# Moving vector work between heads and ahead of the expert gate in an eight-core cross-attention and mixture kernel

## The chip, the cores and the metric

The kernel runs on all eight cores of one Trainium2 chip, one tile of 128 query rows on each core, with no exchange between cores. The metric is the device time of the slowest core in microseconds (us). A core has TensorE (PE, matrix products), VectorE (DVE), ScalarE (ACT), GpSimd (POOL, used here only at the start) and SyncE (SP, which issues every transfer).

## The reference, cut to what matters

```python
x = x + fake_quant_matmul(layernorm(x), ctx)              # layer 0 "attention"
x = x + lora_moe_ffn(layernorm(x), ...)                   # layer 0 mixture, 8 experts
# layer 1 attention: 32 heads of 128, 8 key/value groups of 4 heads, 1024 context rows
q = rmsnorm(layernorm(x) @ q_proj.T); k = rmsnorm(ctx @ k_proj.T); v = ctx @ v_proj.T
attn = softmax(q @ k.T / sqrt(128) + mask)
x = x + (attn @ v) @ o_proj.T
# layer 1 mixture: 64 experts of rank 8, the best 16 of them
h = layernorm(x)
q = h @ Wq.T                      # 16 columns
scores = q @ keys.T               # 64 columns
gate = softmax over the top 16 of scores, 0 elsewhere
z = h @ A.T                       # 512 columns = 64 experts x 8
x = x + ((z * gate) @ B.T) * 2
```

## The kernel before

Products are made to near fp32 accuracy from fp16 halves. Each fp32 operand is split into a high half (ScalarE, function `high` for weights) and a low half (VectorE, function `low`, line L655: 128x1024 elements). Each product is three passes: high x high, high x low, low x high (`PASSES`).

Weights come from HBM in pieces of 128x1024 fp32 (512 KB) through a ring of five staging buffers. `SPLITS` is the order of all pieces; SP's queue loads piece q when piece q-5 has had its low half made (`load_w`). Since the counters `w_hi` and `w_lo` count pieces, ScalarE and VectorE must take them in just this order. Which piece is split with which head is a table written by hand, `SPLIT_WITH`.

The attention loop runs over 32 heads t = 0 to 31; group g = t // 4, place in the group i = t % 4. All engines have their program in this order, and each engine executes in order:

- TensorE, head t: scores of head t+3 (L1167, 6 matmuls), turns the probabilities of head t (L1182, 8 transposes in two halves), then 12 matmuls: for i = 0, 1 the weighted values of group g-1 (`weigh`, L1196); for i = 2, 3 the two halves of that group's output product (`share`, through `product`, L1045). Between them, up to head 5, stand the last query and key tiles (L1090) with their transposes (L1101).
- VectorE, head t: `invert` (L869) and for one head in four `divide` (L874); for i = 2 `value_low` (L879), the low half of the group's values; `share_add` (L886), which adds a share to the residual `xa`; `add_mask` of head t+3 (L861); the low half of the turned probabilities (L924, twice); then the weights' low halves (L655). In heads 2 to 4 there is also the norm of a late tile (`unit`, L732 to L736) and `turned_low` (L715, L718).
- ScalarE, head t: `exp` of head t+2 (L566), `value_high` (L574), `divide` (L579), the high halves of the turned probabilities (L616, twice), then weights' high halves (L480).

Both the values of a group and the second half of a share use bank 2. `weigh(g, 0)` therefore waits until the second share of group g-1 has been added:

```python
if g:
    pe.wait_ge(share_used, added(g - 1, 1))
```

`share(0, 0)`, at head 6, waits for `o_lo`, the end of `value_low(0)`, and for all four pieces of the first output weight O0. `score(t)` waits for the mask of head t-1 up to head 12, and of head t-2 after that.

After head 31 come the last group's values, its shares, the layer norm (L958, L961), its transposes (L1059) and the router. TensorE makes the router's product (L1283, `rq_pass`, 8 matmuls for each half of the rows' columns and each pass), a first part of z (L1290, `z_pass`), the scores (L1308), and the rest of z. VectorE takes the top 16 (L998 to L1011), adds a share (L886), forms the gate (L1014), its sum's reciprocal and scale (L1016, L1017), scales the gate (L1018) and multiplies z by it (L1022). Then TensorE turns the gated z (L1315), ScalarE and VectorE split it (L646, L1027), and TensorE makes the output (L1045) which L1033 adds to `xa` in three pieces.

Of the kernel before, what the change touches and what calls it, by code (L numbers as in the profile page):

```python
# [9 lines left out]
ALU = mybir.AluOpType  # L10
# [62 lines left out]
ITEMS += [(f"O{g}", W_O + g, 2 if g % 2 else 0) for g in range(NG)] + [("A", W_A, 3), ("B", W_B, 4)]  # L73
A_WITH = {19: 0, 23: 1, 27: 2, 29: 3}
A_ITEM = len(ITEMS) - 2
FIRST, A_PIECES, SPLITS = {}, [], []
for n, (name, _, _) in enumerate(ITEMS):
    FIRST[name] = len(SPLITS)
    if name != "A":
        for c in range(2 if name == "S" else PIECES):  # L80
            SPLITS.append((n, c))
            if name[0] == "O" and HG * int(name[1]) + c in A_WITH:
                A_PIECES.append(len(SPLITS))
                SPLITS.append((A_ITEM, A_WITH[HG * int(name[1]) + c]))
RING_W = 5
# [10 lines left out]
SPLIT_WITH = {0: (56, 57)}  # L96
O_WITH = (3, 3, 4, 5, 6, 7, 8, 9, 10, 11, 11, 12, 13, 14, 15, 15)
FIRST_O = [name for name, _, _ in ITEMS].index("O0")
for g in range(NG):
    for c in range(PIECES):  # L100
        t = O_WITH[HG * g + c] if g < 4 else HG * g + c
        SPLIT_WITH[t] = SPLIT_WITH.get(t, ()) + (SPLITS.index((FIRST_O + g, c)),)
        if t in A_WITH:
            SPLIT_WITH[t] += (A_PIECES[A_WITH[t]],)
SPLIT_WITH[NH - 2] += SPLIT_WITH[NH - 1]
SPLIT_WITH[NH - 1] = (FIRST["B"], FIRST["B"] + 1)
TILES = NH
# [51 lines left out]
def build(nc, x, ctx_kn, ctx_t, mask, quant, wblk, wra, lora_b, bias, normw, wqr, keys_t, out):  # L159
    with ExitStack() as mem:  # L160
# [219 lines left out]
        def x_half(n):  # L380
            return xa[:, n * W512:(n + 1) * W512]
# [13 lines left out]
        with nc.Block() as block:  # L395
# [74 lines left out]
            def _(act):  # L470
# [130 lines left out]
                for t in range(TILES):  # L601
# [22 lines left out]
                    for q in SPLIT_WITH.get(t, ()):  # L624
                        high(q)
                high(FIRST["B"] + 2)
                value_high(NG - 1, 1)
                high(FIRST["B"] + 3)

# [20 lines left out]
            def _(dve):  # L650
# [252 lines left out]
                for t in range(TILES):  # L903
# [5 lines left out]
                    if i == 2 and g >= 1:  # L909
                        value_low(g - 1)  # L910
                    if i == 0 and g >= 2:
                        share_add(g - 2, 1)
                    if i == 3 and (g - 1, 0) in ADDED:
# [19 lines left out]
                    if t in LATE_TURNED:  # L933
                        turned_low(LATE_TURNED[t])
                    for q in SPLIT_WITH.get(t, ()):
                        low(q)
                share_add(NG - 2, 1)
# [5 lines left out]

                dve.wait_ge(w_hi, FIRST["B"])
                link(nc.vector.tensor_scalar(w_mean[0][:, :], w_sum[:, :], 1.0 / D, None, ALU.mult))
# [6 lines left out]
                link(nc.vector.tensor_scalar(first_eps, first, first, LN_EPS, ALU.mult, ALU.mult))  # L952
                low(FIRST["B"] + 2)

# [30 lines left out]
                def chain_wait():  # L985
# [25 lines left out]
                link(nc.vector.match_replace(rep2b, m16[:, 1, :], rep2a, -BIG))  # L1011
                share_add(NG - 1, 0)
                dve.wait_ge(exp2_done, 1)
                link(nc.vector.scalar_tensor_tensor(gt, rep2b, -BIG, ex2, ALU.is_equal, ALU.mult,  # L1014
                                                    accum_out=sc2[:, 1:2]))
                link(nc.vector.reciprocal(sc2[:, 2:3], sc2[:, 1:2]))  # L1016
                link(nc.vector.tensor_scalar(sc2[:, 3:4], sc2[:, 2:3], gain, SCALING_TWO * IWSC, ALU.mult, ALU.mult))  # L1017
                link(nc.vector.tensor_scalar(gt, gt, sc2[:, 3:4], None, ALU.mult))  # L1018
                for half in range(2):
                    experts, cols = slice(half * NX // 2, (half + 1) * NX // 2), slice(half * BOT // 2, (half + 1) * BOT // 2)  # L1020
                    dve.wait_ge(z_done, half + 1)
                    nc.vector.tensor_tensor(zg[:, cols].rearrange("p (e r) -> p e r", r=XR),  # L1022
                                            z_bank[half][:, cols].rearrange("p (e r) -> p e r", r=XR),
                                            gt[:, experts].unsqueeze(2).broadcast_to([P, NX // 2, XR]), ALU.mult)\
                        .then_inc(zg_done, 1)
                    dve.wait_ge(z_hi, half + 1)
                    nc.vector.tensor_tensor(zt_half(1, half), zt_turned(half), zt_half(0, half), ALU.subtract)\  # L1027
                        .then_inc(z_lo, 1)
                share_add(NG - 1, 1)
                for i, (n, cols) in enumerate(LAST_PIECES):  # L1030
                    dve.wait_ge(share_used, added(NG - 1, n))
                    dve.wait_ge(y_done, i + 1)
                    nc.vector.scalar_tensor_tensor(x_half(n)[:, cols], y_piece(n, cols), IWSC, x_half(n)[:, cols],  # L1033
                                                   ALU.mult, ALU.add).then_inc(y_added, 1)
# [4 lines left out]
            def _(pe):  # L1039
# [350 lines left out]
```

## Time and profile before

| | |
|---|---|
| median of 3 runs | 425.88 us (425.74 to 425.88) |
| the profiled execution, its time | 425.63 us |
| span of the slowest core in it | 423.9 us (all cores 422.2 to 423.9) |
| PE busy | 416.7 us |
| DVE busy | 354.2 us |
| ACT busy | 272.1 us |
| time outside the span | 1.7 us |

The span runs from the first to the last instruction of a core. Where an engine is idle just before a group of instructions, the timeline gives the idle time in square brackets with the instruction that ended it. Matmuls are pipelined and their ends are modelled: a matmul's row lasts longer than the step to the next one. A short wait of TensorE is therefore found by the steps from start to start, not by the idle time.

### The profile page before, as it was taken

How to read it: one execution, taken by the hardware profiler on the slowest of the kernel's cores; microseconds unless marked ns; L12 is line 12 of the kernel's file. 1: busy time of each engine (PE TensorE's matmuls, PEld its weight loads, DVE VectorE, ACT ScalarE, POOL GpSimd, SP SyncE). 2: the span in 40 equal slices, each digit the busy share in tenths (PEclk: the TensorE clock that was granted, in tenths of full speed). 3: DMA queues.
4: the chain of work that ended last, by engine and by line, in shares of the span. 5: the costliest groups of instructions: out<-in, count | busy, mean ns of one | idle time of the engine just before them, and what ended most of it. 6: DMA issues, size and time to landing. Idle time of an engine off the chain costs nothing.

```text
span 423.9 us, 6169 instructions; the slowest of 8 cores (422.2 to 423.9 us)
## 1 busy us (share of the span) xinstructions
PE 416.7 (98%) x2203; PEld 218.1 (51%) x2203; DVE 354.2 (84%) x782; ACT 272.1 (64%) x541; POOL 1.3 (0%) x10
## 2 busy tenths in 40 slices
PE   8999999999999999999999999999999999999996
PEld 3444444454455544555545555555555555556664
DVE  1679986982589998799995988989989898989983
ACT  2649664233256654666636868889989898899530
POOL 1000000000000000000000000000000000000000
DMA  7899997371826658478771340454545564546401
GB/s 114 280 277 298 278 271 197 81 196 49 188 69 189 193 147 208 109 158 201 179 160 48 99 101 12 138 121 103 165 112 152 119 170 106 153 112 180 106 0 49
DMA packets 18782, 62.36 MB, mean 147 GB/s; under 512 B 2368, under 2 KB 2752, under 8 KB 18752
## 3 DMA queue, kind: packets, MB, share of 16 engines
q1 hardware_dynamic: 18752, 61.98, 57.3%
q8 instruction: 17, 0.28, 0.3%
q14 instruction: 13, 0.11, 0.1%
HBM read 61.45 MB, written 0.52 MB: 146 GB/s over the span
## 4 chain that ended last, share of the span: by engine, by line
PE 90%; DVE 5%; DMA 2%; issue 1%; ACT 0%; SPq 0%; DVEq 0%
PE psum L1090 48%; PE psum L1045 14%; PE psum L1167 9%; PE psum L1196 8%; PE psum L1182 6%; PE psum L1101 2%; DMA v_mem<-in_ctx_t 2%; PE psum L1209 1%; DVE w_mem L655 1%; DVE c_mem L924 1%; DVE w_mem L861 1%; PE psum L1121 1%; PE psum L1059 1%; PE psum L1290 0%; PE psum L1283 0%
## 5 line engine op out<-in xcount | busy, mean ns | idle before, releaser
L1090 PE MATMUL psum<-w_mem,c_mem 128*128 128x512 f16 x768 | 169.7, 379 | 0.5 <-DVE c_mem L836 0.3
L1090 PEld LDWEIGHTS psum<-w_mem,c_mem 128*128 128x128 f16 x768 | 75.0, 98 | 88.2 <-DVE c_mem L836 0.8
L655 DVE SCALAR_TENSOR_TENSOR w_mem<-stage,w_mem 128x1024 f16<-128x1024 f32 x84 | 100.1, 1219 | 0.7 <-ACT w_mem L477 0.2
L480 ACT ACTIVATE w_mem<-stage 128x1024 f16<-128x1024 f32 x80 | 82.2, 1068 | 0.7 <-DMA stage<-in_wblk 0.7
L527 ACT ACTIVATE junk<-psum 128x128 bf16<-128x128 f32 x96 | 25.2, 280 | 51.5 <-PE psum L1090 51.5
L1167 PE MATMUL psum<-k_mem,q_mem 128*128 128x512 f16 x192 | 46.7, 379 | 0.4 <-DVE stat L861 0.3
L861 DVE CUSTOM_DVE_ANT_0 w_mem<-psum,maskt 128x1024 f32<-128x1024 f32 x32 | 39.0, 1220 | 8.6 <-issue 8.3
L616 ACT ACTIVATE c_mem<-psum 128x512 f16<-128x512 f32 x64 | 34.7, 597 | 17.8 <-PE psum L1182 17.8
L1045 PE MATMUL psum<-w_mem,h_mem 128*128 128x512 f16 x192 | 44.0, 379 | 0.7 <-DVE h_mem L879 0.7
L1090 PE MATMUL psum<-w_mem,ht 128*128 128x512 f16 x192 | 42.9, 379 | 0.0
L924 DVE TENSOR_TENSOR c_mem<-psum,c_mem 128x512 f16<-128x512 f32 x64 | 41.1, 684 | 0.6 <-ACT c_mem L616 0.6
L566 ACT ACTIVATE w_mem<-w_mem,stat 128x1024 f32<-128x1024 f32 x32 | 37.0, 1156 | 3.7 <-DVE stat L861 3.7
L1196 PE MATMUL psum<-c_mem,v_mem 128*128 128x512 f16 x168 | 38.6, 379 | 0.0
L518 ACT ACTIVATE v_mem<-psum 128x512 f16<-128x512 f32 x16 | 9.5, 593 | 39.7 <-PE psum L1090 39.7
L1182 PE MATMUL psum<-ident,w_mem 128*128 128x128 f32 x256 | 33.2, 273 | 0.0
L1182 PEld LDWEIGHTS psum<-ident,w_mem 128*128 128x128 f32 x256 | 30.0, 140 | 6.2
L1167 PEld LDWEIGHTS psum<-k_mem,q_mem 128*128 128x128 f16 x192 | 18.6, 98 | 21.7 <-DVE stat L861 0.6
L1090 PEld LDWEIGHTS psum<-w_mem,ht 128*128 128x128 f16 x192 | 18.8, 98 | 21.1
L1045 PEld LDWEIGHTS psum<-w_mem,h_mem 128*128 128x128 f16 x192 | 18.7, 98 | 20.0 <-issue 0.9
L579 ACT ACTIVATE w_mem<-w_mem,stat 128x1024 f32<-128x1024 f32 x25 | 28.8, 1152 | 0.0
L1196 PEld LDWEIGHTS psum<-c_mem,v_mem 128*128 128x128 f16 x168 | 16.0, 98 | 17.7 <-DVE xa L886 1.1
L726 DVE SCALAR_TENSOR_TENSOR v_mem<-psum,v_mem 128x512 f16<-128x512 f32 x16 | 11.0, 686 | 15.6 <-ACT v_mem L518 15.6
(165 smaller groups left out, 397.0 us busy)
## 6 DMA issues: line engine op xcount, KB each, us to landing
stage<-in_wblk SPq DMA_DIRECT2D x92, 512.0 KB, 5.5
k_mem<-in_ctx_kn SPq DMA_DIRECT2D x8, 512.0 KB, 6.0
v_mem<-in_ctx_t SPq DMA_DIRECT2D x5, 512.0 KB, 7.2
stage<-in_wblk SPq DMA_DIRECT2D x8, 256.0 KB, 9.3
v_mem<-in_ctx_t SPq DMA_DIRECT2D x6, 256.0 KB, 9.2
stage<-in_wra SPq DMA_DIRECT2D x1, 544.0 KB, 7.6
xa<-in_x SPq DMA_DIRECT2D x1, 512.0 KB, 5.8
stage<-in_lora_b SPq DMA_DIRECT2D x1, 512.0 KB, 6.8
```

What stands on the lines that cost most here:

```text
L480: nc.scalar.activation(parts(q, 0), staged(q), ACT.Copy, scale=WSC).then_inc(w_hi, 1)
L566: nc.scalar.activation(prob[r], prob[r], ACT.Exp, bias=stat[:, 0, r:r + 1], scale=-1.0, accum_out=stat[:, 1, r:r + 1]).then_inc(exped, 1)
L579: nc.scalar.activation(prob[r], prob[r], ACT.Copy, scale=stat[:, 2, r:r + 1]).then_inc(normed[0], 1)
L616: nc.scalar.activation(pt[g % 2][0][:, 4 * c:4 * c + 4, i * P:(i + 1) * P], turn_bank[c].rearrange("p (k n) -> p k n", k=4), ACT.Copy).the ...
L655: nc.vector.scalar_tensor_tensor(parts(q, 1), staged(q), WSC, parts(q, 0), ALU.mult, ALU.subtract)\
L861: nc.vector.tensor_tensor_reduce(out=prob[r].rearrange("p (n w) -> p n w", n=2), in0=psum[:, score_bank(t):score_bank(t) + 2, :], in1=mask ...
L924: nc.vector.tensor_tensor(part[1], turn_bank[c].rearrange("p (k n) -> p k n", k=4), part[0], ALU.subtract).then_inc(p_lo, 1)
L1045: ins = nc.tensor.matmul(dst, left[k][l], right[k][r], start=(first and k == 0 and (l, r) == PASSES[0]), stop=(last and k == n - 1 and (l, ...
L1090: ins = nc.tensor.matmul(bank[u % UNIT_BANKS], left, w[r][:, k, :], start=(k == 0 and (l, r) == PASSES[0]), stop=(k == KC - 1 and (l, r) = ...
L1167: ins = nc.tensor.matmul(bank[score_bank(t) + n], qt[l][:, t, :], kt[r][:, g, n * W512:(n + 1) * W512], start=((l, r) == PASSES[0]), stop= ...
L1182: ins = nc.tensor.transpose(turn_bank[c][:, j * P:(j + 1) * P], prob[t % RING_E][:, k * P:(k + 1) * P], ident[:, :])
L1196: ins = nc.tensor.matmul(value_bank(g), v[l][:, g // HG, k, g % HG * P:(g % HG + 1) * P], pt[g % 2][r][:, k, :], start=(k == 0 and (l, r) ...
```

## The change

The change moves work and adds no arithmetic but for one scalar operand:

1. The four pieces of B, the last weight, are split with heads 18, 22, 26 and 31, each beside an output weight's piece. Before, they were all split from head 31 on, two of them between the steps of the last layer norm.
2. The second share of group g-1 is added in head 4g+3, behind the first low half of that head, and not at the start of head 4g+4.
3. The first output weight O0 is split with heads 2, 3, 5, 5 in place of 3, 3, 4, 5. Its last piece gets its low half on VectorE in head 6, behind `value_low(0)` and ahead of the mask of head 9. `share(0, 0)` waits for each head's piece by itself.
4. The gate is used unscaled; the reciprocal and the scale go into the last additions to `xa` as a column operand. The gating of z's first half comes ahead of the share's addition.
5. On TensorE, four matmuls of z follow each of the first two pairs of router passes.

```diff
-A_WITH = {19: 0, 23: 1, 27: 2, 29: 3}
+BESIDE_O = {18: (B_ITEM, 0), 19: (A_ITEM, 0), 22: (B_ITEM, 1), 23: (A_ITEM, 1), 26: (B_ITEM, 2), 27: (A_ITEM, 2), 29: (A_ITEM, 3)}
...
-O_WITH = (3, 3, 4, 5, 6, 7, 8, 9, 10, 11, 11, 12, 13, 14, 15, 15)
+O_WITH = (2, 3, 5, 5, 6, 7, 8, 9, 10, 11, 11, 12, 13, 14, 15, 15)
...
-SPLIT_WITH[NH - 1] = (FIRST["B"], FIRST["B"] + 1)
+SPLIT_WITH[NH - 1] = (len(SPLITS) - 1,)
...
-                    if i == 0 and g >= 2:
-                        share_add(g - 2, 1)
+                    if t == HG + 2:
+                        low(FIRST_O_END)
...
-                    for q in SPLIT_WITH.get(t, ()):
-                        low(q)
+                    for n, q in enumerate(SPLIT_WITH.get(t, ())):
+                        if q != FIRST_O_END:
+                            low(q)
+                        if n == 0 and i == HG - 1 and 1 <= g < NG - 1:
+                            share_add(g - 1, 1)
...
-                low(FIRST["B"] + 2)
...
-                low(FIRST["B"] + 3)
...
-                share_add(NG - 1, 0)
                 dve.wait_ge(exp2_done, 1)
                 link(nc.vector.scalar_tensor_tensor(gt, rep2b, -BIG, ex2, ALU.is_equal, ALU.mult,
                                                     accum_out=sc2[:, 1:2]))
-                link(nc.vector.reciprocal(sc2[:, 2:3], sc2[:, 1:2]))
-                link(nc.vector.tensor_scalar(sc2[:, 3:4], sc2[:, 2:3], gain, SCALING_TWO * IWSC, ALU.mult, ALU.mult))
-                link(nc.vector.tensor_scalar(gt, gt, sc2[:, 3:4], None, ALU.mult))
...
+                gate_z(0)
+                share_add(NG - 1, 0)
+                gated_low(0)
+                gate_z(1)
                 share_add(NG - 1, 1)
+                gated_low(1)
+                link(nc.vector.reciprocal(sc2[:, 2:3], sc2[:, 1:2]))
+                link(nc.vector.tensor_scalar(sc2[:, 3:4], sc2[:, 2:3], gain, SCALING_TWO * IWSC, ALU.mult, ALU.mult))
...
-                    nc.vector.scalar_tensor_tensor(x_half(n)[:, cols], y_piece(n, cols), IWSC, x_half(n)[:, cols],
+                    nc.vector.scalar_tensor_tensor(x_half(n)[:, cols], y_piece(n, cols), sc2[:, 3:4], x_half(n)[:, cols],
...
+                split_wait(pe, "A")
                 for c in range(2):
                     pe.wait_ge(h_hi, 5 + c)
                     for l in range(2):
                         rq_pass(l, 0, range(4 * c, 4 * c + 4))
-                split_wait(pe, "A")
-                z_pass(0, 0, 0, range(KC // 2))
+                    z_pass(0, 0, 0, range(4 * c, 4 * c + 4))
```

How the order on VectorE moves, at three places and on TensorE at one. `L869`, `L861` and `L924` are the inversion, the mask and the probabilities' low halves; in the changed file the same lines are two lower.

VectorE from the end of head 4 to head 6, before:

```order
L715 TENSOR_TENSOR k_mem<-psum,k_mem 128x4x128 [waits t_hi]
L655 SCALAR_TENSOR_TENSOR w_mem<-stage,w_mem 128x1024 [waits w_hi]
L869 RECIPROCAL stat<-stat 128x1 [waits exped]
L861 ISA w_mem,stat<-psum,maskt 128x1024 [waits p_turned,scored]
L861 ISA stat 128x1
L924 TENSOR_TENSOR c_mem<-psum,c_mem 128x4x128 [waits p_hi] x2
L655 SCALAR_TENSOR_TENSOR w_mem<-stage,w_mem 128x1024 [waits w_hi]
L869 RECIPROCAL stat<-stat 128x1 [waits exped]
L879 TENSOR_TENSOR h_mem<-psum,h_mem 128x512 [waits o_hi]
L861 ISA w_mem,stat<-psum,maskt 128x1024 [waits p_turned,scored]
```

The same place in the changed kernel:

```order
L713 TENSOR_TENSOR k_mem<-psum,k_mem 128x4x128 [waits t_hi]
L867 RECIPROCAL stat<-stat 128x1 [waits exped]
L859 ISA w_mem,stat<-psum,maskt 128x1024 [waits p_turned,scored]
L859 ISA stat 128x1
L922 TENSOR_TENSOR c_mem<-psum,c_mem 128x4x128 [waits p_hi] x2
L653 SCALAR_TENSOR_TENSOR w_mem<-stage,w_mem 128x1024 [waits w_hi]
L867 RECIPROCAL stat<-stat 128x1 [waits exped]
L877 TENSOR_TENSOR h_mem<-psum,h_mem 128x512 [waits o_hi]
L653 SCALAR_TENSOR_TENSOR w_mem<-stage,w_mem 128x1024 [waits w_hi]
L859 ISA w_mem,stat<-psum,maskt 128x1024 [waits p_turned,scored]
```

The weight's low half that stood at the end of head 4 is gone from there, and one stands in head 6 between `value_low` and the mask.

VectorE from the mask of head 11 to that of head 12, before:

```order
L861 ISA w_mem,stat<-psum,maskt 128x1024 [waits p_turned,scored]
L861 ISA stat 128x1
L924 TENSOR_TENSOR c_mem<-psum,c_mem 128x4x128 [waits p_hi] x2
L655 SCALAR_TENSOR_TENSOR w_mem<-stage,w_mem 128x1024 [waits w_hi] x2
L869 RECIPROCAL stat<-stat 128x1 [waits exped]
L886 SCALAR_TENSOR_TENSOR xa<-psum,xa 128x512 [waits share_used,share_done]
```

And in the changed kernel:

```order
L859 ISA w_mem,stat<-psum,maskt 128x1024 [waits p_turned,scored]
L859 ISA stat 128x1
L922 TENSOR_TENSOR c_mem<-psum,c_mem 128x4x128 [waits p_hi] x2
L653 SCALAR_TENSOR_TENSOR w_mem<-stage,w_mem 128x1024 [waits w_hi]
L884 SCALAR_TENSOR_TENSOR xa<-psum,xa 128x512 [waits share_used,share_done]
L653 SCALAR_TENSOR_TENSOR w_mem<-stage,w_mem 128x1024 [waits w_hi]
L867 RECIPROCAL stat<-stat 128x1 [waits exped]
```

The share's addition has moved ahead of one low half and one inversion.

VectorE from the last step of the top 16 to the second half of z, before:

```order
L1011 MATCH_REPLACE c_mem<-m,c_mem 128x64 [waits v_links]
L886 SCALAR_TENSOR_TENSOR xa<-psum,xa 128x512 [waits share_used,share_done,v_links]
L1014 SCALAR_TENSOR_TENSOR c_mem,sc<-c_mem 128x64 [waits exp2_done]
L1016 RECIPROCAL sc<-sc 128x1 [waits v_links]
L1017 TENSOR_SCALAR sc<-sc,st 128x1 [waits v_links]
L1018 TENSOR_SCALAR c_mem<-c_mem,sc 128x64 [waits v_links]
L1022 TENSOR_TENSOR c_mem<-psum,c_mem 128x256 [waits z_done,v_links]
L1027 TENSOR_TENSOR c_mem<-psum,c_mem 128x256 [waits z_hi]
```

And in the changed kernel:

```order
L1010 MATCH_REPLACE c_mem<-m,c_mem 128x64 [waits v_links]
L1012 SCALAR_TENSOR_TENSOR c_mem,sc<-c_mem 128x64 [waits exp2_done,v_links]
L1018 SCALAR_TENSOR_TENSOR c_mem<-psum,c_mem 128x256 [waits z_done,v_links]
L884 SCALAR_TENSOR_TENSOR xa<-psum,xa 128x512 [waits share_used,share_done]
L1025 TENSOR_TENSOR c_mem<-psum,c_mem 128x256 [waits z_hi]
```

Between the top 16 and the gated z (L1022 before, L1018 now) stands one instruction where five stood.

TensorE in the changed kernel, behind the router's first 8 matmuls (`L1296`) up to the scores (`L1320`); z is `L1303`:

```order
L1303 MATMUL psum<-k_mem,ht 128x256 x4
L1296 MATMUL psum<-ht,wq_s 16x128 [waits h_hi]
L1296 MATMUL psum<-ht,wq_s 16x128 x7
L1303 MATMUL psum<-k_mem,ht 128x256 x4
L1296 MATMUL psum<-ht,wq_s 16x128 [waits h_lo]
L1296 MATMUL psum<-ht,wq_s 16x128 x3
L1296 MATMUL psum<-ht,wq_s 16x128 [waits h_lo]
L1296 MATMUL psum<-ht,wq_s 16x128 x3
L1303 MATMUL psum<-k_mem,ht 128x256 x6
L1320 MATMUL psum<-keys,rq 128x64 [waits rq_copied]
L1303 MATMUL psum<-k_mem,ht 128x256 x26
```

Before, the 16 router matmuls stood together, ten of z came ahead of the scores (now 14) and 30 behind them (now 26).

## Rows read from the trace of the kernel before

**Rows 1.** The page: busy time, share of the span and instructions of each engine

```profile
PE 416.7 (98%) x2203; PEld 218.1 (51%) x2203; DVE 354.2 (84%) x782; ACT 272.1 (64%) x541; POOL 1.3 (0%) x10
```

**Rows 2.** Timeline of PE, heads 5 and 6: start us, us, instruction, [idle before]

```profile
271.02 0.60 PE L1101 MATMUL psum<-ident,h_mem 128*128 128x128 f32 x4
271.97 1.47 PE L1167 MATMUL psum<-k_mem,q_mem 128*128 128x512 f16 x6 [0.34 <-DVE stat L861]
273.27 1.04 PE L1182 MATMUL psum<-ident,w_mem 128*128 128x128 f32 x8
275.00 2.75 PE L1045 MATMUL psum<-w_mem,h_mem 128*128 128x512 f16 x12 [0.69 <-DVE h_mem L879]
```

**Rows 3.** Timeline of DVE, heads 4 to 6

```profile
269.49 1.22 DVE L655 SCALAR_TENSOR_TENSOR w_mem<-stage,w_mem 128x1024 f16<-128x1024 f32 x1
...
270.70 1.21 DVE L861 CUSTOM_DVE_ANT_0 w_mem<-psum,maskt 128x1024 f32<-128x1024 f32 x1
...
274.23 0.67 DVE L879 TENSOR_TENSOR h_mem<-psum,h_mem 128x512 f16<-128x512 f32 x1
```

**Rows 4.** Timeline of ACT, heads 4 to 6

```profile
268.56 1.12 ACT L616 ACTIVATE c_mem<-psum 128x512 f16<-128x512 f32 x2
269.52 1.11 ACT L480 ACTIVATE w_mem<-stage 128x1024 f16<-128x1024 f32 x1
271.94 1.15 ACT L566 ACTIVATE w_mem<-w_mem,stat 128x1024 f32<-128x1024 f32 x1 [1.31 <-DVE stat L861]
...
273.09 0.58 ACT L574 ACTIVATE h_mem<-psum 128x512 f16<-128x512 f32 x1
```

**Rows 5.** Timeline of PE, heads 20 and 21

```profile
341.27 1.04 PE L1182 MATMUL psum<-ident,w_mem 128*128 128x128 f32 x8
342.29 2.76 PE L1196 MATMUL psum<-c_mem,v_mem 128*128 128x512 f16 x12
...
346.19 1.04 PE L1182 MATMUL psum<-ident,w_mem 128*128 128x128 f32 x8
347.06 2.75 PE L1196 MATMUL psum<-c_mem,v_mem 128*128 128x512 f16 x12
```

**Rows 6.** Who waited for what writes or reads the residual xa

```profile
  PEld psum L1196: 1.1, 5
```

**Rows 7.** Timeline of DVE, start of head 20

```profile
341.56 0.67 DVE L886 SCALAR_TENSOR_TENSOR xa<-psum,xa 128x512 f32<-128x512 f32 x1
```

**Rows 8.** Busy time of each engine from head 20 to head 24

```profile
342.29:361.48 19.19, 19.19 (x106) 10.61 (x105) 17.64 (x29) 17.05 (x27) 0.00 (x0) 1.00 0.54 136
```

**Rows 9.** Timeline of PE, router to the turning of z

```profile
406.03 1.31 PE L1283 MATMUL psum<-ht,wq_s 128*16 128x128 f16 x16
407.28 0.61 PE L1290 MATMUL psum<-k_mem,ht 128*128 128x256 f16 x4
407.82 0.61 PE L1283 MATMUL psum<-ht,wq_s 128*16 128x128 f16 x8
...
409.12 0.43 PE L1308 MATMUL psum<-keys,rq 16*128 16x64 f32 x2
409.49 3.45 PE L1290 MATMUL psum<-k_mem,ht 128*128 128x256 f16 x30
413.81 0.44 PE L1315 MATMUL psum<-ident,c_mem 128*128 128x128 f32 x2 [0.87 <-DVE c_mem L1022]
```

**Rows 10.** Timeline of DVE and ACT, gate and gated z

```profile
412.33 0.21 DVE L1014 SCALAR_TENSOR_TENSOR c_mem<-c_mem 128x64 f32<-128x64 f32 x1
...
412.59 0.16 DVE L1016 RECIPROCAL sc<-sc 128x1 f32<-128x1 f32 x1
...
413.33 0.42 DVE L1022 TENSOR_TENSOR c_mem<-psum,c_mem 128x256 f32<-128x256 f32 x1
...
411.53 0.44 ACT L643 ACTIVATE c_mem<-c_mem,sc,st 128x64 f32<-128x64 f32 x1 [2.80 <-DVE sc L1009]
```

**Rows 11.** Timeline of DVE, the last norm: two 128x512 operations with a column operand

```profile
403.79 1.54 DVE L961 SCALAR_TENSOR_TENSOR h<-psum,st,h 128x512 f32<-128x512 f32 x2
```

More of the change, by code:

```diff
@@ L73 @@
 ITEMS += [(f"O{g}", W_O + g, 2 if g % 2 else 0) for g in range(NG)] + [("A", W_A, 3), ("B", W_B, 4)]
-A_WITH = {19: 0, 23: 1, 27: 2, 29: 3}
-A_ITEM = len(ITEMS) - 2
-FIRST, A_PIECES, SPLITS = {}, [], []
-for n, (name, _, _) in enumerate(ITEMS):
+A_ITEM, B_ITEM = ([name for name, _, _ in ITEMS].index(n) for n in "AB")
+BESIDE_O = {18: (B_ITEM, 0), 19: (A_ITEM, 0), 22: (B_ITEM, 1), 23: (A_ITEM, 1), 26: (B_ITEM, 2), 27: (A_ITEM, 2), 29: (A_ITEM, 3)}
+FIRST, SPLITS = {}, []
+for n, (name, _, _) in enumerate(ITEMS[:A_ITEM]):
     FIRST[name] = len(SPLITS)
[L79 to L84, printed above, removed]
+    for c in range(2 if name == "S" else PIECES):
+        SPLITS.append((n, c))
+        if name[0] == "O" and HG * int(name[1]) + c in BESIDE_O:
+            SPLITS.append(BESIDE_O[HG * int(name[1]) + c])
+SPLITS.append((B_ITEM, PIECES - 1))
 RING_W = 5
@@ L102 @@
         SPLIT_WITH[t] = SPLIT_WITH.get(t, ()) + (SPLITS.index((FIRST_O + g, c)),)
-        if t in A_WITH:
-            SPLIT_WITH[t] += (A_PIECES[A_WITH[t]],)
+        if t in BESIDE_O:
+            SPLIT_WITH[t] += (SPLITS.index(BESIDE_O[t]),)
+FIRST_O_END = SPLITS.index((FIRST_O, PIECES - 1))
 SPLIT_WITH[NH - 2] += SPLIT_WITH[NH - 1]
-SPLIT_WITH[NH - 1] = (FIRST["B"], FIRST["B"] + 1)
+SPLIT_WITH[NH - 1] = (len(SPLITS) - 1,)
 TILES = NH
@@ L625, in _ @@
                         high(q)
-                high(FIRST["B"] + 2)
                 value_high(NG - 1, 1)
-                high(FIRST["B"] + 3)
                 def square_sum(c):
@@ L941, in _ @@
                 value_low(NG - 1, 1)
-                dve.wait_ge(w_hi, FIRST["B"])
+                dve.wait_ge(w_hi, len(SPLITS) - 1)
                 link(nc.vector.tensor_scalar(w_mean[0][:, :], w_sum[:, :], 1.0 / D, None, ALU.mult))
@@ L1015, in _, with gate_z, gated_low @@
                                                     accum_out=sc2[:, 1:2]))
-                link(nc.vector.reciprocal(sc2[:, 2:3], sc2[:, 1:2]))
-                link(nc.vector.tensor_scalar(sc2[:, 3:4], sc2[:, 2:3], gain, SCALING_TWO * IWSC, ALU.mult, ALU.mult))
-                link(nc.vector.tensor_scalar(gt, gt, sc2[:, 3:4], None, ALU.mult))
-                for half in range(2):
+                def gate_z(half):
                     experts, cols = slice(half * NX // 2, (half + 1) * NX // 2), slice(half * BOT // 2, (half + 1) * BOT // 2)
                     dve.wait_ge(z_done, half + 1)
[L1022 to L1025, printed above, removed]
+                    nc.vector.scalar_tensor_tensor(zg[:, cols].rearrange("p (e r) -> p e r", r=XR),
+                                                   z_bank[half][:, cols].rearrange("p (e r) -> p e r", r=XR), IWSC,
+                                                   gt[:, experts].unsqueeze(2).broadcast_to([P, NX // 2, XR]),
+                                                   ALU.mult, ALU.mult).then_inc(zg_done, 1)
+                def gated_low(half):
                     dve.wait_ge(z_hi, half + 1)
@@ L1220, in share @@
                     pe.wait_ge(o_lo, g + 2 if g == NG - 1 and heads[0] else g + 1)
+                    if g == 0 and n == 0:
+                        for i in heads:
+                            lo_wait(pe, SPLITS.index((FIRST_O, i)))
+                            ins = product(share_bank[n], [[x[:, i * P:(i + 1) * P] for x in ot[g % 2]]],
+                                          [[x[:, i, 0:W512] for x in w]], first=i == 0, last=False)
+                        ins.then_inc(share_done, 1)
+                        return
                     split_wait(pe, f"O{g}")
@@ L1304, in _ @@
                 ins.then_inc(rq_done, 1)
-                z_pass(0, 0, 0, range(KC // 2, KC))
-                z_pass(0, 0, 1, range(KC // 4))
+                z_pass(0, 0, 1, range(3 * KC // 4))
                 pe.wait_ge(rq_copied, 1)
                 nc.tensor.matmul(rq_bank[:, 256:256 + NX], rq[:, :], keys[:, :], start=True, stop=True).then_inc(sc_done, 1)
-                z_pass(0, 0, 1, range(KC // 4, KC))
+                z_pass(0, 0, 1, range(3 * KC // 4, KC))
                 z_pass(0, 1, 0).then_inc(z_done, 1)
```

## The prediction

> **What bounds the kernel.** I read the page first: TensorE is busy 98% of the span [rows 1]. So time can only be won where TensorE waits, and a wait counts only by the step from one matmul's start to the next. I went through PE's timeline for steps longer than the same pair takes elsewhere. From the first head on there are four kinds.
>
> - Heads 5 to 6. Eight transposes step on in 0.87 us (346.19 to 347.06, [rows 5]), so four take 0.44. The four at 271.02 are followed only at 271.97: a wait of 0.51, ended by VectorE's mask of head 8, which runs from 270.70 to 271.91 [rows 2, 3]. The eight at 273.27 are followed at 275.00 and not 274.14: a wait of 0.86, ended by `value_low`, 274.23 + 0.67 = 274.90 [rows 2, 3].
> - The start of every group from head 12 to 28. The transposes at 341.27 are followed at 342.29, 1.02 later in place of 0.87 [rows 5]: 0.15 us, five times [rows 6]. It is the share's addition, which ends at 341.56 + 0.67 = 342.23 [rows 7].
> - The tail. The 30 matmuls of z at 409.49 step on by 0.109 each (the group's 3.45 less the 0.18 by which a z's row outlasts its step, over 30), so the next could start at 412.77; the turning of z starts at 413.81, 0.06 after the gated z (413.33 + 0.42) [rows 9, 10]. A wait of 1.03.
> - A wait of 0.20 before head 13's scores, which I come back to below.
>
> **Part 3, the first output weight.** The low half at 269.49 leaves head 4. It held VectorE 1.13 us (the inversion follows at 270.62; its row lasts 1.22 [rows 3]). In heads 2 and 3 together two low halves stand as before two did in head 3, and VectorE also ran behind before: one less up to head 4 means the mask of head 8 ends at least 1.1 us before 271.91, ahead of 271.46, when TensorE wants it. The 0.51 goes in full.
>
> The next release is a chain over ScalarE. Before, ScalarE's exp of head 8 waited 1.31 for that mask [rows 4]; now it does not, but ScalarE has one more high half in head 5. Its turned probabilities of head 5 (before at 268.56, held by a `divide`) can start 0.63 after the transposes on TensorE, at 268.19. Then 0.96 (268.56 to 269.52), two high halves of 0.95 to 271.05, the exp's 1.15 (271.94 to 273.09), so `value_high` starts at 272.20 in place of 273.09, and ends 0.58 later at 272.78 [rows 4]. VectorE has by then done its low half of head 5 and the inversion (272.3), so `value_low` runs from 272.82 to 273.49, and TensorE may go on at 273.6. It arrives at 271.46 + 2.17 = 273.63 (275.00 - 0.86 - 271.97 = 2.17). The 0.86 goes too, with nothing to spare: the margin is a few hundredths. The last piece's low half on VectorE, 273.4 to 274.6, is asked for by the fourth head of `share(0, 0)`, 9 of its 12 matmuls (2.59 us) after its start: 275.6. Behind it the mask of head 9 ends at 275.8 and TensorE asks for it at 276.2. No new wait; if one of the two slips by more than 0.4, that much comes back.
>
> The 0.20 before head 13's scores stays. VectorE works from the mask of head 11, which waits for TensorE's scores, straight to the last query tile's low half; that stretch has the same instructions as before, so it is late by the same amount. Sum: 0.51 + 0.86 = **1.37**; bounds 0.5 (only the first) and 1.6 (the third as well).
>
> **Part 2, the share.** In head 4g+3 the share's matmuls end while VectorE is at the first low half, so the addition does not hold VectorE up; it ends 1.2 us before TensorE needs bank 2. 5 x 0.147 = **0.73**; bounds 0 and 0.73.
>
> **Part 1, B.** Heads 18 to 27 get three low and three high halves, one for each group. A group takes 19.19 us, in which VectorE is busy 17.64 and ScalarE 17.05 [rows 8]: 1.55 and 2.14 are idle. The low half needs 1.14, the high half 0.95. Within the group the low half of head 18 falls into head 19's idle time before its mask, which VectorE spent waiting for scores; ScalarE runs 0.3 late into heads 19 and 20 and catches up in head 21, where it was idle. TensorE needs from VectorE the turned halves of the previous head, more than 1.5 us early now, and `value_low`, which comes behind idle time. Transfers: piece q still has about three heads (14 us) behind piece q-5, and lands in about 5. Cost 0; without the cover three times up to 1.14. In the last norm two low halves go away. They stand where VectorE waits for the mean and for TensorE's last share, so this brings at most 0.1.
>
> **Parts 4 and 5, the tail.** The order of the chain is: first router pass, scores, top 16, exp, gate, gated z, turning.
>
> Scores first. Before, 3.09 us lie between the first router pass (406.03) and the scores (409.12), with 0.26 of waiting for the second half (406.03 to 407.28 is 1.25 for two eights; with steps of 0.056 and one switch they need 0.99). Now it is three blocks of eight at 0.55 (407.82 onwards: 8 x 0.056 + 0.10), two of four z at 0.54 (407.28 to 407.82), and six z at 0.76: 3.49, and the waiting is filled. With the start perhaps 0.05 earlier, the scores come 0.35 later [rows 9].
>
> Each switch between router and z costs 0.10, since four z take 0.54 in a block and 4 x 0.109 in a run; the change adds two switches [rows 9]. The Trainium skill ("TensorEngine Tiling (Array Packing)", Tiling Modes) says that changing the tiling mode drains TensorE, which speaks against this part. If a drain is taken as the 0.18 by which a z's row outlasts its step, each added switch costs 0.18 and the tail's gain is 0.16 less; the rows show 0.10.
>
> Then the gate. The exp started at 411.53 and took 0.44 [rows 10]; now 411.88 to 412.32. No share stands in the way, so the gate (412.33 before) starts at 412.35. Its step to the next instruction was 0.26 (412.33 to 412.59); the next is now the gated z itself: 412.61 to 413.03, against 413.33 to 413.75. The operation now has one multiplication more. L886 has the same two on 512 columns and takes 0.67 [rows 7], so half the columns in 0.42 fits it, too; bound +0.1. TensorE turns at 413.09 in place of 413.81: 0.72. It still waits, now 0.4. The share's addition fits in the time in which TensorE turns and ScalarE copies, the second half's operations lie behind TensorE's z and output products, and reciprocal and scale ahead of the first output. At the very end the last addition has a column operand: L961 with one takes 1.54 for two (one 0.75), L886 without 0.67 [rows 7, 11]: +0.07. Sum 0.72 - 0.07 = **0.65**; bounds 0.3 and 0.85.
>
> **Sum.** 1.37 + 0.73 + 0.65 = 2.75. The profiled execution took 425.63, which gives 422.88; the median is 0.25 above it: 425.88 - 2.75 = 423.13. A difference of 0.2%, 0.85 us, is about what the measurement can tell.
>
> **Rivals.**
> - *The start stays late.* The chain over ScalarE has two high halves in head 5 and no margin. If it is one high half later than I have it, 0.95 comes back, or the mask of head 9 is late. Then about 0.4 is left of 1.37: 424.1. For: the margin. Against: 1.31 idle before the exp [rows 4].
> - *VectorE has no time for B.* Placed between masks, its idle 1.55 a group is not usable; the three low halves cost 3 x 1.14, and the share's addition is late as before. -1.37 - 0.65 + 3.42 = +1.40: 427.3, slower. It decides from 0.96 us a group that is not covered, since slower by 0.85 needs 2.87. Against: the masks are asked for a head later, so the low halves can slide into the idle time [rows 8].
> - *TensorE gives it back.* The change doesn't do what it says: every wait that goes uncovers another just below, as 0.4 in the tail. Only the five small waits and half the tail are won: 425.88 - 1.05 = 424.8, or down to nothing, 425.7. For: VectorE is busy 84% and has queues of waits. Against: steps between the waits named are regular.
>
> **Chances.** Forecast, 422.7 to 423.6: 0.70. Late start, 423.6 to 424.5: 0.15. Given back, 424.5 and above but not slower: 0.10 (half of it within 0.2%). VectorE full: 0.03. Better than 422.7: 0.02. The range takes in the forecast, its better side and the nearer half of the late start, about 8 in 10: 422.6 to 424.0. Faster 0.92, same 0.05, slower 0.03.
>
> **What would show it.** No step over 0.87 after the transposes of heads 12, 16, 20, 24, 28; the first output product at 273.6; VectorE 18.8 busy a group; scores at 409.5 and the turning at 413.1, both less the 2.1 won ahead of them. I am wrong if PE's timeline shows a wait in heads 5 to 9 or 18 to 28.

## The result and the profile after

The changed kernel takes 423.15 us (median; 423.09 to 423.46 in 4 runs) against 425.88: ratio 0.9941, 95% interval 0.9929 to 0.9953, or 2.0 to 3.0 us less. The forecast was 423.1, with a range of 422.6 to 424.0. Executions of 460 to 509 us (508.78 for one of before), in which the slowest cores' granted clock was 0.81 to 0.91 where it was recorded, are left out of every median here and below.

The page of the changed kernel, beside [rows 1]. Its slowest core is core 7, that of before is core 3; the steps compared below agree within 0.03 us on all eight cores.

```profile
span 421.3 us, 6169 instructions; the slowest of 8 cores (420.4 to 421.3 us)
PE 414.5 (98%) x2203; PEld 218.0 (52%) x2203; DVE 354.0 (84%) x781; ACT 272.5 (65%) x541; POOL 1.3 (0%) x10
```

The engines have all but the same work (VectorE one instruction less); TensorE has fewer holes. The changed file's lines are shifted: L1173 scores, L1188 transposes of probabilities, L1202 values, L1051 products, L859 mask, L877 `value_low`, L653 low halves, L884 the share's addition.

PE's timeline in heads 5 to 7 (start, duration, instruction), against [rows 2]:

```profile
270.55 0.60 PE L1107 MATMUL psum<-ident,h_mem 128*128 128x128 f32 x4
270.99 1.46 PE L1173 MATMUL psum<-k_mem,q_mem 128*128 128x512 f16 x6
272.28 1.04 PE L1188 MATMUL psum<-ident,w_mem 128*128 128x128 f32 x8
273.16 2.75 PE L1051 MATMUL psum<-w_mem,h_mem 128*128 128x512 f16 x12
275.75 1.46 PE L1173 MATMUL psum<-k_mem,q_mem 128*128 128x512 f16 x6
```

The steps are 0.44 and 0.88: both waits are gone, on all eight cores. What VectorE and ScalarE do there, against [rows 3, 4]:

```profile
268.46 1.21 DVE L859 CUSTOM_DVE_ANT_0 w_mem<-psum,maskt 128x1024 f32<-128x1024 f32 x1
...
272.35 0.69 DVE L877 TENSOR_TENSOR h_mem<-psum,h_mem 128x512 f16<-128x512 f32 x1 [0.27 <-ACT h_mem L574]
272.96 1.22 DVE L653 SCALAR_TENSOR_TENSOR w_mem<-stage,w_mem 128x1024 f16<-128x1024 f32 x1
274.09 1.22 DVE L859 CUSTOM_DVE_ANT_0 w_mem<-psum,maskt 128x1024 f32<-128x1024 f32 x1
```

```profile
267.73 1.09 ACT L616 ACTIVATE c_mem<-psum 128x512 f16<-128x512 f32 x2 [0.42 <-PE psum L1188]
268.70 2.00 ACT L480 ACTIVATE w_mem<-stage 128x1024 f16<-128x1024 f32 x2
270.59 1.15 ACT L566 ACTIVATE w_mem<-w_mem,stat 128x1024 f32<-128x1024 f32 x1
...
271.73 0.59 ACT L574 ACTIVATE h_mem<-psum 128x512 f16<-128x512 f32 x1
```

The chain is the one that the prediction laid out: turned halves, two high halves in one go, exp, `value_high`, and VectorE idle 0.27 until it. `value_low` ends at 273.04 and TensorE goes on at 273.16. Behind it the mask of head 9 ends at 275.3, asked for at 275.75.

PE at the start of group 5 and VectorE in heads 18 to 20, against [rows 5, 7]:

```profile
339.11 1.04 PE L1188 MATMUL psum<-ident,w_mem 128*128 128x128 f32 x8
339.98 2.75 PE L1202 MATMUL psum<-c_mem,v_mem 128*128 128x512 f16 x12
```

```profile
333.44 1.22 DVE L653 SCALAR_TENSOR_TENSOR v_mem<-stage,v_mem 128x1024 f16<-128x1024 f32 x1
...
334.69 1.23 DVE L859 CUSTOM_DVE_ANT_0 w_mem<-psum,maskt 128x1024 f32<-128x1024 f32 x1
...
337.33 1.23 DVE L653 SCALAR_TENSOR_TENSOR w_mem<-stage,w_mem 128x1024 f16<-128x1024 f32 x1
338.47 0.68 DVE L884 SCALAR_TENSOR_TENSOR xa<-psum,xa 128x512 f32<-128x512 f32 x1
339.07 1.22 DVE L653 SCALAR_TENSOR_TENSOR k_mem<-stage,k_mem 128x1024 f16<-128x1024 f32 x1
```

The step is 0.87 at all five places. B's piece (`v_mem`) ends just where the mask of head 22 can start, in the idle time before it. The addition ends at 339.15; TensorE's product that needs the bank starts 0.8 later. A group in the window view, against [rows 8]:

```profile
340.54:359.58 19.04, 19.04 (x106) 10.65 (x104) 18.77 (x30) 17.92 (x27) 0.00 (x0) 1.00 0.62 166
```

19.04 in place of 19.19, with VectorE at 18.77: 99% full.

The tail on PE, against [rows 9], and the gate on VectorE and ScalarE, against [rows 10]:

```profile
403.48 0.61 PE L1296 MATMUL psum<-ht,wq_s 128*16 128x128 f16 x8
404.03 0.61 PE L1303 MATMUL psum<-k_mem,ht 128*128 128x256 f16 x4
404.57 0.61 PE L1296 MATMUL psum<-ht,wq_s 128*16 128x128 f16 x8
...
406.96 0.43 PE L1320 MATMUL psum<-keys,rq 16*128 16x64 f32 x2
407.32 3.01 PE L1303 MATMUL psum<-k_mem,ht 128*128 128x256 f16 x26
410.67 0.44 PE L1327 MATMUL psum<-ident,c_mem 128*128 128x128 f32 x2 [0.34 <-DVE c_mem L1018]
```

```profile
409.93 0.23 DVE L1012 SCALAR_TENSOR_TENSOR c_mem<-c_mem 128x64 f32<-128x64 f32 x1 [0.39 <-ACT c_mem L641]
...
410.19 0.42 DVE L1018 SCALAR_TENSOR_TENSOR c_mem<-psum,c_mem 128x256 f32<-128x256 f32 x1
```

```profile
409.37 0.44 ACT L641 ACTIVATE c_mem<-c_mem,sc,st 128x64 f32<-128x64 f32 x1 [2.80 <-DVE sc L1008]
```

From the scores to the turning it is 3.71 us (4.69 before); from the first router pass to the scores 3.48 (3.09 before). TensorE could turn z at 410.17 and waits 0.50.

### The profile page after: what moved, and what is told of

It is laid out like the page before. It is cut to its first block, busy times and chain, and to the rows that moved or that the text cites. A ratio compares the mean times of both kernels' runs of the same rounds, so it can differ in the third digit from the quotient of the medians.

```text
span 421.3 us, 6169 instructions; the slowest of 8 cores (420.4 to 421.3 us)
## 1 busy us (share of the span) xinstructions
PE 414.5 (98%) x2203; PEld 218.0 (52%) x2203; DVE 354.0 (84%) x781; ACT 272.5 (65%) x541; POOL 1.3 (0%) x10
## 4 chain that ended last, share of the span: by engine, by line
PE 95%; DMA 2%; DVE 1%; ACT 0%; issue 0%; SPq 0%; DVEq 0%
PE psum L1096 49%; PE psum L1051 14%; PE psum L1173 10%; PE psum L1202 9%; PE psum L1188 7%; PE psum L1107 2%; DMA v_mem<-in_ctx_t 2%; PE psum L1215 1%; PE psum L1127 1%; PE psum L1065 1%; PE psum L1303 0%; PE psum L1296 0%; DVE h L961 0%; DVE c_mem L834 0%; PE psum L1327 0%
## 5 line engine op out<-in xcount | busy, mean ns | idle before, releaser
L1096 PE MATMUL psum<-w_mem,c_mem 128*128 128x512 f16 x768 | 169.7, 379 | 1.0 <-DVE w_mem L839 0.6
L1096 PEld LDWEIGHTS psum<-w_mem,c_mem 128*128 128x128 f16 x768 | 75.0, 98 | 88.7 <-DVE w_mem L839 1.1
L653 DVE SCALAR_TENSOR_TENSOR w_mem<-stage,w_mem 128x1024 f16<-128x1024 f32 x84 | 100.3, 1219 | 1.1 <-ACT w_mem L477 0.2
L1173 PE MATMUL psum<-k_mem,q_mem 128*128 128x512 f16 x192 | 46.7, 379 | 0.0
L1051 PE MATMUL psum<-w_mem,h_mem 128*128 128x512 f16 x192 | 44.1, 379 | 0.0
L1096 PE MATMUL psum<-w_mem,ht 128*128 128x512 f16 x192 | 42.9, 379 | 0.0
L859 DVE CUSTOM_DVE_ANT_0 w_mem<-psum,maskt 128x1024 f32<-128x1024 f32 x32 | 38.9, 1217 | 3.6 <-issue 3.3
L1202 PE MATMUL psum<-c_mem,v_mem 128*128 128x512 f16 x168 | 38.5, 379 | 0.0
L1188 PE MATMUL psum<-ident,w_mem 128*128 128x128 f32 x256 | 33.2, 273 | 0.0
L1188 PEld LDWEIGHTS psum<-ident,w_mem 128*128 128x128 f32 x256 | 29.9, 140 | 6.3 <-issue 0.2
L1096 PEld LDWEIGHTS psum<-w_mem,ht 128*128 128x128 f16 x192 | 18.8, 98 | 21.1
L1173 PEld LDWEIGHTS psum<-k_mem,q_mem 128*128 128x128 f16 x192 | 18.7, 98 | 21.1 <-DVE q_mem L716 0.5
L1051 PEld LDWEIGHTS psum<-w_mem,h_mem 128*128 128x128 f16 x192 | 18.6, 98 | 19.3 <-DVE h_mem L877 0.2
L1202 PEld LDWEIGHTS psum<-c_mem,v_mem 128*128 128x128 f16 x168 | 16.4, 98 | 16.7
```

The source lines that it names most:

```text
L653: nc.vector.scalar_tensor_tensor(parts(q, 1), staged(q), WSC, parts(q, 0), ALU.mult, ALU.subtract)\
L859: nc.vector.tensor_tensor_reduce(out=prob[r].rearrange("p (n w) -> p n w", n=2), in0=psum[:, score_bank(t):score_bank(t) + 2, :], in1=mask ...
L1051: ins = nc.tensor.matmul(dst, left[k][l], right[k][r], start=(first and k == 0 and (l, r) == PASSES[0]), stop=(last and k == n - 1 and (l, ...
L1096: ins = nc.tensor.matmul(bank[u % UNIT_BANKS], left, w[r][:, k, :], start=(k == 0 and (l, r) == PASSES[0]), stop=(k == KC - 1 and (l, r) = ...
L1173: ins = nc.tensor.matmul(bank[score_bank(t) + n], qt[l][:, t, :], kt[r][:, g, n * W512:(n + 1) * W512], start=((l, r) == PASSES[0]), stop= ...
L1188: ins = nc.tensor.transpose(turn_bank[c][:, j * P:(j + 1) * P], prob[t % RING_E][:, k * P:(k + 1) * P], ident[:, :])
```

## The experiments

The first group (share_back, b_back, no_z_between, two_three_four) ran on a chip where the kernel before took 425.48 us (median), the third (changed kernel once more, only_gate_2, only_z_2, last_query_first) on one where it took 425.42. The second group ran on one where every kernel, the one before too (440.5), ran at a granted clock of 0.96 to 0.98; its times settle nothing and only its traces are used.

The last column adds up PE's steps in the traces: the waits in the attention loop, and the tail from the product with the weights' mean (`w_mean`) to the end of the last addition, which takes 19.90 us before, 19.31 in the changed kernel, 19.36 in b_back, 18.98 without part 5 and 20.27 in only_z_2.

| kernel | median us | difference to before | ratio, interval | by PE's steps |
|---|---|---|---|---|
| changed kernel, once more | 422.80 | -2.62 | 0.9937, 0.9923 to 0.9950 | -2.58 |
| share_back (without 2) | 424.36 | -1.12 | 0.9969, 0.9957 to 0.9981 | -1.13 |
| b_back (without 1) | 422.96 | -2.52 | 0.9938, 0.9927 to 0.9950 | -2.64 |
| no_z_between (without 5) | 422.62 | -2.86 | 0.9928, 0.9916 to 0.9940 | -2.91 |
| two_three_four (2, 3, 4) | 422.38 | -3.10 | 0.9925, 0.9912 to 0.9938 | -3.02 |
| only_gate_2 (4) | 424.42 | -1.00 | 0.9976, 0.9966 to 0.9986 | -0.92 |
| only_z_2 (5) | 425.82 | +0.40 | 1.0010, 1.0001 to 1.0019 | +0.38 |
| last_query_first | 422.53 | -2.89 | 0.9929, 0.9916 to 0.9941 | -3.11 |

**Part 2 undone.**

```diff
+                    if i == 0 and g >= 2:
+                        share_add(g - 2, 1)
...
-                        if n == 0 and i == HG - 1 and 1 <= g < NG - 1:
-                            share_add(g - 1, 1)
```

> The changed kernel with part 2 alone undone: the second share is added again at the start of head 4g+4. Theory: the B pieces have filled VectorE's idle time, so the addition now comes later than it did before; at heads 12 and 16 TensorE waits 0.15 us, at 20, 24 and 28 about 0.43 (the low halves end 0.6 earlier than they do with the addition among them, at 339.60 in the trace of the changed kernel, then inversion and addition to 340.35, asked for at 339.98): 1.6 us, 424.75. Rival, parts that add up: 5 x 0.147 = 0.73, 423.9.

Measured 424.36; by the differences to before it is 1.50 above the changed kernel. The trace of the start of head 20:

```profile
338.93 1.22 DVE L653 SCALAR_TENSOR_TENSOR k_mem<-stage,k_mem 128x1024 f16<-128x1024 f32 x1
...
340.14 0.67 DVE L884 SCALAR_TENSOR_TENSOR xa<-psum,xa 128x512 f32<-128x512 f32 x1
```

```profile
339.58 1.04 PE L1188 MATMUL psum<-ident,w_mem 128*128 128x128 f32 x8
340.87 2.76 PE L1202 MATMUL psum<-c_mem,v_mem 128*128 128x512 f16 x12 [0.25 <-DVE xa L884]
```

1.29 - 0.87 = 0.42 of waiting at heads 20, 24 and 28 (0.43 was foretold), 0.15 at heads 12 and 16: 1.56 in all. A wait of 0.11 that the changed kernel has at head 30 (next experiment) is not there, so 1.45 is expected from the steps and 1.50 was measured. By the traces, part 2 is worth 0.73 where B is not among the heads and 1.45 where it is. The rival, that the parts add up independently, falls.

**Part 1 undone.**

```diff
-BESIDE_O = {18: (B_ITEM, 0), 19: (A_ITEM, 0), 22: (B_ITEM, 1), 23: (A_ITEM, 1), 26: (B_ITEM, 2), 27: (A_ITEM, 2), 29: (A_ITEM, 3)}
+BESIDE_O = {19: (A_ITEM, 0), 23: (A_ITEM, 1), 27: (A_ITEM, 2), 29: (A_ITEM, 3)}
...
-SPLIT_WITH[NH - 1] = (len(SPLITS) - 1,)
+SPLIT_WITH[NH - 1] = (FIRST["B"], FIRST["B"] + 1)
...
+                low(FIRST["B"] + 2)
                 dve.wait_ge(mean_done, 1)
...
+                low(FIRST["B"] + 3)
                 split_turned(2, h4_bank)
```

> The changed kernel with part 1 alone undone: the four pieces of B are split from head 31 on again, two low halves inside the last norm. Theory: the pieces cost nothing and brought nothing, the low halves in the norm stand in VectorE's waits: within 0.1 us of the changed kernel, 423.1. Rival: their move is what shortened the tail, and without it the last norm is later: 0.3 us or more, 423.5 and above.

422.96, equal to the changed kernel (422.80; 2.52 and 2.62 below before) within the runs' spread. Moving B brought nothing in time. In the traces it gains a little in one place and loses a little more in another. From the product with `w_mean` to the first router pass the changed kernel takes 4.49 us, b_back and the kernel before 4.54: the two low halves stood in a wait and cost 0.05. The loss is at head 30, here on core 7:

```profile
385.01 2.78 PE L1215 MATMUL psum<-c_mem,v_mem 128*128 128x256 f16 x24
387.72 2.76 PE L1051 MATMUL psum<-w_mem,h_mem 128*128 128x512 f16 x12
```

The step is 2.71; before (387.61 to 390.23) and in b_back it is 2.62. The eight transposes ahead of it take 0.02 more on most cores. VectorE on core 3:

```profile
383.67 1.29 DVE L922 TENSOR_TENSOR c_mem<-psum,c_mem 128x512 f16<-128x512 f32 x2 [0.42 <-ACT c_mem L616]
385.19 1.23 DVE L653 SCALAR_TENSOR_TENSOR w_mem<-stage,w_mem 128x1024 f16<-128x1024 f32 x1 [0.24 <-ACT w_mem L477]
386.33 1.22 DVE L653 SCALAR_TENSOR_TENSOR k_mem<-stage,k_mem 128x1024 f16<-128x1024 f32 x1
387.47 0.68 DVE L877 TENSOR_TENSOR h_mem<-psum,h_mem 128x512 f16<-128x512 f32 x1
```

`value_low` ends at 388.15 and TensorE's product starts at 388.21, 0.09 late. VectorE is not full here: it waits twice for ScalarE. And ScalarE is late, because it has B's third high half in head 26 and then no idle time up to head 30; in b_back it still has 0.57 of idle in head 27. Counted from the start of the 24 matmuls above, `value_high` ends at 0.83 in b_back and at 1.09 in the changed kernel, and `value_low` at 2.39 and 2.65, both 0.26 later. In share_back the wait at head 28 holds TensorE back by more than that, and the one at head 30 is gone.

**Part 5 undone, and parts 2 to 4 alone.** The first puts the eight router passes together again; the second is b_back with that edit as well.

```diff
-                    z_pass(0, 0, 0, range(4 * c, 4 * c + 4))
+                split_wait(pe, "A")
+                z_pass(0, 0, 0, range(KC // 2))
...
-                z_pass(0, 0, 1, range(3 * KC // 4))
+                z_pass(0, 0, 0, range(KC // 2, KC))
+                z_pass(0, 0, 1, range(KC // 4))
```

> The changed kernel with part 5 alone undone: z stands behind all router passes of the first kind again. Theory: the part is a loss now, since the chain scores to gate decides when z can be turned: the scores come 0.4 us earlier, the gated z too, and TensorE, which then has its four matmuls of z behind the scores, arrives at 0.3 earlier than it turns now and waits no more. 0.3 us faster: 422.85. Rival, as the change intends it: filling the 0.26 wait between the passes helps, so without it 0.1 to 0.3 slower: 423.3 to 423.4.

> The kernel before with parts 2, 3 and 4 alone (neither B among the heads nor z between router passes). Theory: 0.73 + 1.37 + 0.97 = 3.07 faster than before, 422.8, faster than the changed kernel by 0.3. Rival: all five parts are needed, and it is at or above the changed kernel's 423.15.

422.62 and 422.38. Against the changed kernel that is 0.24 and 0.48 less by the differences to before, on another chip. The plainest comparison is within the first group: b_back and two_three_four differ in part 5 alone, and took 422.83 to 423.13 and 422.16 to 422.65 us in five executions each, without overlap. So part 5 costs time; the theory stands and the rival falls. The trace of no_z_between shows the step:

```profile
403.78 1.37 PE L1296 MATMUL psum<-ht,wq_s 128*16 128x128 f16 x16
...
406.93 0.43 PE L1321 MATMUL psum<-keys,rq 16*128 16x64 f32 x2
407.29 3.45 PE L1303 MATMUL psum<-k_mem,ht 128*128 128x256 f16 x30
410.63 0.44 PE L1328 MATMUL psum<-ident,c_mem 128*128 128x128 f32 x2
```

The scores come 3.15 after the first pass (3.48 with z between), and TensorE turns z 3.34 after it starts the 30 matmuls of z, 0.05 later than it could. First pass to turning: 6.85 us; 7.19 in the changed kernel. In two_three_four, without part 1, the first pass to the scores takes 3.10: what B's move gains in the norm is here given back as a longer wait between the router's halves.

**One part alone.** These are the edits of the change itself, put into the kernel before. First on the chip of the second group:

> The kernel before with part 2 alone. Theory: the five waits of 0.147 us go, 425.88 - 0.73 = 425.15. Rival: another wait stands just below, 425.88.

> The kernel before with part 3 alone (first output weight with heads 2, 3, 5, 6, waited for head by head). Theory: 0.51 + 0.86 = 1.37 faster, 424.5, no wait of TensorE in heads 5 to 9. Rival: the chain over ScalarE is a high half later and 0.9 comes back, 425.4.

> The kernel before with part 4 alone (gate unscaled, gated z ahead of the share). Theory: without z between the passes the scores are not later, the gated z is ready as TensorE arrives, the whole wait of 1.03 us goes and the last addition costs 0.07: 424.9. Rival: the part is worth only what the whole tail gained in the changed kernel, 0.65: 425.2.

> The kernel before with part 5 alone (four matmuls of z behind each of the first two router pairs). Theory: the scores come 0.4 us later and all behind them: 426.25, slower. Rival: the filled wait helps, 425.7.

All had medians of 439.0 to 440.3, within the spread of the kernel before there (439.0 to 442.4): times inconclusive. The traces tell of the waits. The wait views of only_share and only_first:

```profile
PE psum L1315 <- DVE c_mem L1022: 0.9, 1, 0.9
PE psum L1045 <- DVE h_mem L879: 0.7, 1, 0.7
PE psum L1167 <- DVE stat L861: 0.4, 1, 0.4
```

```profile
PE psum L1326 <- DVE c_mem L1026: 0.9, 1, 0.9
```

In only_share the waits of heads 5 and 6 and of the tail stand as before, and none of the five steps at the groups' starts is longer than 0.88. In only_first it is the other way round: the waits for the mask and `value_low` are gone and the five of 0.15 are there. Each part takes away its own waits, and no other wait of the attention loop appears. only_gate and only_z show the tails of the repeats below. What parts 2 and 3 are worth in time each by itself was not measured; together they are, by two_three_four and only_gate_2: 3.10 - 1.00 = 2.10, as foretold (0.73 + 1.37).

The other two were run again on a chip at full clock:

> The kernel before with part 4 alone, once more, since the first runs were on a chip where all ran at a lower clock. Theory: the wait of 1.03 us before the turning of z goes whole and the last addition costs 0.07: 0.9 to 1.0 faster than before. Rival: worth the 0.65 that the tail gained in the changed kernel.

> The kernel before with part 5 alone, once more for the same reason. Theory: scores 0.4 us later, and all behind them: 0.3 to 0.4 slower than before. Rival: the filled wait helps, 0.2 faster.

Part 4 alone is 1.0 faster, part 5 alone 0.4 slower, both as the chain has it. The tail of only_z_2, and that of only_gate_2:

```profile
409.11 0.43 PE L1307 MATMUL psum<-keys,rq 16*128 16x64 f32 x2
409.47 3.01 PE L1290 MATMUL psum<-k_mem,ht 128*128 128x256 f16 x26
413.79 0.44 PE L1314 MATMUL psum<-ident,c_mem 128*128 128x128 f32 x2 [1.31 <-DVE c_mem L1022]
```

```profile
409.17 0.43 PE L1315 MATMUL psum<-keys,rq 16*128 16x64 f32 x2
409.53 3.45 PE L1297 MATMUL psum<-k_mem,ht 128*128 128x256 f16 x30
412.87 0.44 PE L1322 MATMUL psum<-ident,c_mem 128*128 128x128 f32 x2
```

Without part 5, part 4 removes the wait; without part 4, part 5 makes it 1.47.

**The changed kernel again, and one step more.** The edit of last_query_first, beside that of no_z_between:

```diff
                         nc.vector.tensor_tensor(part[1], turn_bank[c].rearrange("p (k n) -> p k n", k=4), part[0],
                                                 ALU.subtract).then_inc(p_lo, 1)
+                        if t == 2 * HG + 1 and c == 0:
+                            turned_low(LATE_TURNED[t])
...
-                    if t in LATE_TURNED:
+                    if t in LATE_TURNED and t != 2 * HG + 1:
```

> The changed kernel itself, once more beside the others of this chip. 2.6 to 2.8 us below the kernel before.

> The changed kernel without part 5 and with the last query tile's low half, in head 9, set between the two low halves of the turned probabilities. Theory: it ends 0.6 us earlier, ScalarE's high half being ready, so the wait of 0.20 before head 13's scores goes: 0.3 + 0.2 = 0.5 us below the changed kernel. Rival: the halves of probabilities that now come later hold TensorE up by as much, 0.3 below.

The wait before head 13's scores is gone: PE steps from L1204 at 288.44 to L1175 at 291.03, 2.59, where it was 2.79.

```profile
288.44 2.75 PE L1204 MATMUL psum<-c_mem,v_mem 128*128 128x512 f16 x12
291.03 1.46 PE L1175 MATMUL psum<-k_mem,q_mem 128*128 128x512 f16 x6
```

The time, 422.53, is 0.27 below the changed kernel of the same group (0.5 expected) and no different from no_z_between (2.89 and 2.86 below before), so the 0.20 does not show in the time. By time it is not told from no_z_between and two_three_four. Its edit on top of two_three_four was not tried; the steps would add up to 3.22 (an estimate from the column above).

## Why the prediction was right

- *What bounds the kernel.* Right. TensorE's long steps were the whole story: those named give 2.69 of the 2.75 us, and 0.11 went at one that was not named.
- *Part 3.* Right. Both waits, 0.51 and 0.86, are gone on all eight cores. `value_low` was in time by about 0.1 (273.04 against 273.16), so the margin was as thin as feared. The 0.20 before head 13 stayed at 0.20, and fell only when that chain itself was shortened.
- *Part 2.* Right in size, five times 0.147; the addition ends 0.8 us ahead of its use and not 1.2. But the term was booked as the part's own. With B among the heads part 2 is worth 1.45 by share_back's steps and 1.50 by its time, because parts 1 and 2 share VectorE's idle time.
- *Part 1.* The step "cost 0" failed by little: the traces of all eight cores show 0.11 of new waiting at head 30 (0.09 and 0.02). The prediction let ScalarE run late and catch up in head 21, where it was idle, and took this for every group. After head 26 ScalarE has no idle time left to catch up in, and VectorE and TensorE wait for it. "At most 0.1" from the norm was right: 0.05.
- *Parts 4 and 5.* The sum of the router's blocks was right (3.48 against 3.49). The gate's hand-over was mis-sized: 0.03 was put between the exp's end and the gate, and the rows have 0.12: the exp ends at 409.81, VectorE passes a waiting instruction at 409.85 (the gate now needs two results, ScalarE's exp and VectorE's own last step of the top 16, `exp2_done` and `v_links`), and the gate starts at 409.93. That this instruction is the cause of the 0.09 was not tested. So the chain from the scores is 0.98 shorter and not 1.07. The gated z took 0.42 with its second multiplication. From the first output matmul to the end of the last addition it is 6.18 on core 3 (412.61 to 418.79), 6.12 before (415.27 to 421.39): 0.06 for the 0.07 foretold. The tail's gain, with the 0.05 that B's move brings in the norm, is 0.65 at the turning and 0.59 at the end, where 0.72 and 0.65 were foretold.
- *What the prediction didn't ask.* It summed parts 4 and 5 into one term, and so it did not see that 5 takes back a good third of what 4 gives (0.33 to 0.38 of 0.98 between the first pass and the turning). At each of the two added switches between a stationary operand of 16 and one of 128 columns, the step is 0.093 to 0.096 longer than the same matmul's elsewhere; that is 0.2 of the 0.4 by which the scores come later. The Trainium skill (TensorEngine Tiling (Array Packing), Tiling Modes) says that changing the tiling mode drains TensorE. Those 0.093 to 0.096 us fit that; that they are a drain no run shows, and the 0.18 a switch that the prediction tried for one did not come.
- *The rivals.* None came whole. Late start: the wait is not there. VectorE full: it is nearly so, and with the late addition as well (share_back) it costs 1.5 us, not enough to undo the gain. Given back: 0.11 at head 30, and TensorE still waits 0.50 in the tail, where 0.4 was foretold.

By the steps the terms are 1.37 + 0.73 - 0.11 + 0.65 - 0.06 = 2.58, and core 3's last addition ends 2.60 earlier than before. The medians differ by 2.73 in the first comparison and by 2.62 in the later one. So the sum of 2.75 was 0.17 too high, and that the median came within 0.02 of the forecast is in part luck.

## What to carry to other kernels

When one engine is 98% busy, list the steps between its instructions that are longer than the same pair takes elsewhere, and name the instruction that ends each; the value of a reordering is then a sum of such steps. Follow each chain for one more hop over the engines that did not matter before, up to the last pass of the loop, where the idle time that covers the others can be missing, and look at parts of an edit that use the same idle time or the same chain together, since their values do not add. Filling a wait on the busy engine with work taken from behind a result that another chain waits for makes that result late, and costs time where that chain is the longer one.

## What the runs showed of the hardware

Two effects were not expected. TensorE's wait for the first weights, 10 us into the kernel, differs from core to core of one execution: in the changed kernel's profile it is 0.4, 0.6, 0.9 and 1.3 us on four cores (`PE psum L1096 <- DVE w_mem L839`), and on the other four the view lists none. That is as large as the effects of parts 1 and 5, and the time is that of the slowest core. And on one chip all cores ran at a mean granted clock of 0.96 to 0.98, with 15 us more for the kernel before; even there the waits for VectorE kept their size (0.86 before the first share in only_share, 0.86 at full clock).
